# A state-space, expert and feed-forward block: ScalarE fetches the experts' weights, low-rank pairs multiplied out, one projection for B, C and dt, other units

## The chip, the cores and the metric

The kernel runs on one core of a Trainium2 chip. The time is the device time of one execution in microseconds, taken as the median of several runs. A profiled execution gives the trace, whose own time is told beside its span. TensorE (PE; its weight loads are PEld), VectorE (DVE), ScalarE (ACT), GpSimd (POOL) and SyncE (SP) each run a program of their own and meet at semaphores; DMA transfers run beside them.

## The reference, cut to what matters

```python
x = layernorm(x + attn(x));  x = layernorm(x + ffn(x))          # x: 2 x 2048 tokens of 128
attn(x):  h = x + mamba(rmsnorm(x));  return h + moe(rmsnorm(h))
mamba(x):
    xi, z = split(x @ in_proj_w)                                # 256 each
    xi = silu(causal_conv(xi) + conv_b)                         # 4 taps
    dbc = xi @ x_proj_w                                         # 64 (dt) + 16 (B) + 16 (C)
    delta = softplus(dbc[:, :64] @ dt_proj_w + dt_proj_b)
    h_t = exp(delta_t * A) * h_(t-1) + (delta_t * x_t) * B_t    # 16 states for each of 256
    return ((sum_n h_t * C_t) + D_skip * xi) * silu(z) @ out_proj_w
moe(x):  the two best of 8 experts for each token, (silu(x @ Wg) * (x @ Wu)) @ Wd, weighted
ffn(x):
    H = gelu((x @ U1) @ V1 + b1)                                # 128 -> 32 -> 512
    return (H @ U2) @ V2 + b2                                   # 512 -> 32 -> 128
```

All of it is float32.

## The kernel before, in words

The 4096 tokens go through in eight chunks of 512. A chunk passes six stages: **A** (rmsnorm, in_proj, convolution, the projections of B, C and dt), **B** (the scan over 16 states), **C** (out_proj, residual, router, the slots of each token in its experts' lists, a scatter of the tokens to DRAM), **D** and its **tail** (15 tiles of 128 gathered tokens, each with the weights of one expert, 768 KB), **E** (gather, weighted sum, layernorm) and **F** (feed-forward, layernorm). In iteration i, from -1 to 10, A works on chunk i+1, B on i, C and D on i-1, the tail and E on i-2, F on i-3.

Every iteration is written out as 32 units, and each engine's program goes through them in order: what stands in a unit is issued in that unit, on every engine, behind everything written before it. Two tables of numbers set the order. `MISC` names the unit in which TensorE fills the one shared PSUM bank "misc" for each of its users (`F_H0` to `F_H3`, `C_out`, `A_z0` and so on); ScalarE, in `take` (line 574), or VectorE copies it out one unit later, and the next user waits for that copy (`bank_free`). `WHEN` names the units of the other steps.

In every two units VectorE does one state of the scan: for each half of the 256 channels, a product (line 1008) and a scan (line 1016). ScalarE gives the decays (line 587), TensorE spreads B over the partitions (line 773, `pick` against `bc`) and sums h*C (line 836), and POOL multiplies h by C (line 557). Between them run the expert tiles, one every two units. For tile i, in units counted from the chunk's unit 20: in the unit before, TensorE transposes the tokens (line 783) and ScalarE copies them out, `xsT` (line 596). In the even unit TensorE does gate, up and the tile before's down products (lines 792, 803, 814) and ScalarE the tanh of the gate (line 619). In the odd unit VectorE makes `hid` from it (lines 1025 and 1036). The down product is finished in the next even unit, and in the unit behind it ScalarE copies it, `ys` (line 611); SyncE stores it to DRAM.

There are three buffers for the weights of a tile. SyncE's `load_weights` (lines 369 to 378) reads the expert's number from SBUF, waits for the down product of the tile three before, and issues the fetch, four units ahead of the tile.

B, C and dt come from `act_x` by two products: `A_dt` (64 rows, line 950) and `A_BC` (96 rows: B and C in three copies each). ScalarE takes the second into `bc_full` and rounds it to bf16 in `bc`; VectorE's `A_split` (from line 1186) makes the second and third terms, so that three bf16 rows add up to float32 in the product with `pick`. The feed-forward stage goes through the bank seven times behind its transposes: `F_P` (line 901, one 128 by 32 product), `F_H0` to `F_H3` (line 905, 32 by 128), `F_Q` (lines 911 and 914, four 128 by 32), `F_out` (line 920, with b2 as a 33rd row against a row of ones).

## Time and profile before

| | |
|---|---|
| three runs | 1143.98, 1144.79 and 1148.12 us, median 1144.79 |
| the profiled execution | 1150.26 us, its span 1148.5 us |
| PE | 930.6 us busy, 81% of the span, 4488 instructions |
| PEld | 579.8 us, 50% |
| DVE | 825.6 us, 72%, 1257 instructions |
| ACT | 526.5 us, 46%, 1159 instructions |
| POOL | 597.4 us, 52%, 593 instructions |
| DMA | 160.73 MB, mean 140 GB/s |

Busy time is what an engine's instructions took, without those that issue DMAs or handle registers. The 256 products with C (324.3 us) are over half of POOL's busy time, and the 256 scans (327.7 us) two fifths of VectorE's. The page's 40 slices show TensorE at 6 to 9 tenths from the 5th to the 38th, VectorE at 7 to 9 tenths from the 3rd to the 33rd, and all engines lower at both ends, where the pipeline fills and drains. The chain that ended last is spread over many lines of 1% or less, so the page's shares alone name no single wait.

### The profile page before, as it was taken

The numbers are of one execution on the slowest core, as the hardware profiler recorded it, in microseconds if no ns is written. First come the engines' busy times: TensorE is split into PE (matmuls) and PEld (weight loads), VectorE is DVE, ScalarE is ACT, GpSimd is POOL, SyncE is SP. The second block draws the span as 40 slices with busy tenths as digits, with TensorE's granted clock in tenths as the row PEclk, the third lists the DMA queues.
The fourth block names the chain that finished last, engine by engine and source line by source line (L and its number), as shares of the span: only waits on it lengthen the run. The fifth ranks groups of instructions, "written<-read, shape, count | busy, mean of one in ns | idle before, by whom it ended". The sixth has DMA issues, their size and how long they took to land. (4 is left out here: it accounts for less than half of the span.)

```text
span 1148.5 us, 14852 instructions
## 1 busy us (share of the span) xinstructions
PE 930.6 (81%) x4488; PEld 579.8 (50%) x4488; DVE 825.6 (72%) x1257; ACT 526.5 (46%) x1159; POOL 597.4 (52%) x593
## 2 busy tenths in 40 slices
PE   2458677988989999899989998998899778778714
PEld 1123233566555656565556556654656456666601
DVE  2198987988898888878997889788879872432210
ACT  1534633645464646564556456554555324223301
POOL 1164757545666477646864776476655651240051
PEclk9779879989999999999999989999999999878956
DMA  4111113546454554554554446445544554464300
GB/s 122 38 46 56 56 46 103 184 159 207 170 185 143 168 180 138 171 175 163 169 179 148 142 159 204 127 150 174 190 160 145 209 151 132 142 208 142 120 27 10
DMA packets 81537, 160.73 MB, mean 140 GB/s; under 512 B 12337, under 2 KB 55442, under 8 KB 81458
## 3 DMA queue, kind: packets, MB, share of 16 engines
q1 hardware_dynamic: 77362, 151.38, 39.8%
q0 software_dynamic: 4096, 8.40, 2.5%
q8 instruction: 37, 0.61, 0.2%
q14 instruction: 42, 0.34, 0.1%
HBM read 143.35 MB, written 16.38 MB: 139 GB/s over the span
## 5 line engine op out<-in xcount | busy, mean ns | idle before, releaser
L557 POOL TENSOR_TENSOR hc<-h,c_rows 128x512 f32<-128x512 f32 x256 | 324.3, 1282 | 232.9 <-DVE h L1016 167.1
L1016 DVE TENSOR_TENSOR_SCAN h<-decay,carry,bank 128x512 f32<-128x512 f32 x256 | 327.7, 1280 | 25.3 <-ACT decay L587 0.5
L836 PE MATMUL bank<-hc,ident 128*128 128x512 f32 x512 | 268.8, 626 | 7.5 <-POOL hc L557 7.5
L1008 DVE TENSOR_TENSOR bank<-dx,bank 128x512 f32<-128x512 f32 x256 | 177.1, 692 | 14.8 <-PE bank L773 6.2
L587 ACT ACTIVATE decay<-delta,a_neg 128x512 f32<-128x512 f32 x256 | 169.3, 711 | 3.7 <-DVE delta L1198 3.5
L792 PEld LDWEIGHTS bank<-xsT,w_tile 128*128 128x128 f32 x960 | 128.1, 205 | 84.8 <-issue 77.3
L1025 DVE SCALAR_TENSOR_TENSOR th_gate<-th_gate,bank 128x512 f32<-128x512 f32 x120 | 81.3, 677 | 119.7 <-ACT th_gate L619 119.6
L792 PE MATMUL bank<-xsT,w_tile 128*128 128x128 f32 x960 | 143.8, 297 | 23.7 <-DVE th_gate L1025 11.5
L596 ACT ACTIVATE xsT<-bank,w_rms 128x128 f32<-128x128 f32 x120 | 44.1, 367 | 207.5 <-PE bank L783 207.5
L803 PE MATMUL bank<-xsT,w_tile 128*128 128x128 f32 x960 | 136.7, 289 | 0.0
L836 PEld LDWEIGHTS bank<-hc,ident 128*128 128x128 f32 x512 | 90.7, 200 | 89.2 <-issue 64.3
L814 PE MATMUL bank<-w_tile,hid 128*128 128x128 f32 x960 | 130.9, 281 | 1.0 <-DVE hid L1036 1.0
L803 PEld LDWEIGHTS bank<-xsT,w_tile 128*128 128x128 f32 x960 | 127.0, 206 | 0.0
L814 PEld LDWEIGHTS bank<-w_tile,hid 128*128 128x128 f32 x960 | 121.7, 198 | 4.2 <-issue 2.4
L512 POOL DMA_INDIRECT y_sel<-ys_dram,slot x64 | 63.4, 990 | 86.7 <-DMA ys_dram<-ys 68.7
L619 ACT ACTIVATE th_gate<-bank 128x512 f32<-128x512 f32 x120 | 70.9, 591 | 81.9 <-PE bank L792 81.5
L773 PE MATMUL bank<-bc,pick 96*128 96x512 bf16 x128 | 51.3, 401 | 52.6 <-DVE bank L1008 52.6
L1036 DVE TENSOR_TENSOR hid<-th_gate,bank 128x512 f32<-128x512 f32 x120 | 82.7, 689 | 13.1 <-PE bank L803 2.2
L611 ACT ACTIVATE ys<-bank 128x128 f32<-128x128 f32 x120 | 32.8, 273 | 102.9 <-PE bank L814 102.9
L505 POOL DMA_INDIRECT xs_dram<-hn,slot x64 | 62.8, 981 | 32.2 <-issue 15.2
L783 PE MATMUL bank<-ident,xs 128*128 128x128 f32 x120 | 34.4, 287 | 20.5 <-ACT ys L611 19.1
L773 PEld LDWEIGHTS bank<-bc,pick 96*128 96x128 bf16 x128 | 12.9, 101 | 73.0 <-DVE bank L1008 66.1
(160 smaller groups left out, 1020.6 us busy)
## 6 DMA issues: line engine op xcount, KB each, us to landing
w_tile<-in_L_attn_experts SPq DMA_DIRECT2D x120, 768.0 KB, 4.5
c_rows<-c_dram SPq DMA_DIRECT2D x64, 512.0 KB, 5.4
xs<-xs_dram SPq DMA_DIRECT2D x120, 64.0 KB, 4.1
ys_dram<-ys SPq DMA_DIRECT2D x120, 64.0 KB, 4.2
x_in<-in_L_attn_hidden_states SPq DMA_DIRECT2D x8, 256.0 KB, 3.1
out<-y_out SPq DMA_DIRECT2D x8, 256.0 KB, 5.4
xs_dram<-h SPq DMA_DIRECT2D x2, 960.0 KB, 6.4
xs_dram<-hn,slot POOLq DMA_INDIRECT x64
```

Of the source, the lines that this page charges most:

```text
L557: pool.tensor_tensor(out=hc[:, total % NC_BUF, half, :], in0=h[:, total % NHB, half, :], in1=c_rows[:, m % 2, n % 2 * T:(n % 2 + 1) * T], ...
L587: act.activation(decay[:, n % ND, half, :], delta[q][:, half, :], ACT.Exp, scale=a_neg[:, half, n:n + 1]).then_inc(decay_ready, 1)
L619: act.activation(th_gate[:, i % 2, :], g_bank[:, :], ACT.Tanh, scale=0.5).then_inc(th_gate_ready, 1)
L773: pe.matmul(b_bank[:, :], pick[:, n:n + 1].to_broadcast([3 * 2 * NS, P]), bc[s.parity(stage)][:, :], start=True, stop=True).then_inc(b_fil ...
L792: last = pe.matmul(g_bank[:, f * P:(f + 1) * P], w_tile[n % NW][:, 0, f, :], xsT[:, i % 2, :], start=True, stop=True)
L803: last = pe.matmul(up_bank[:, f * P:(f + 1) * P], w_tile[n % NW][:, 1, f, :], xsT[:, i % 2, :], start=True, stop=True)
L814: last = pe.matmul(xy_bank[:, 0:D], hid[:, i % 2, f * P:(f + 1) * P], w_tile[n % NW][:, 2, f, :], start=(f == 0), stop=(f == NQ - 1))
L836: add = pe.matmul(state_bank[half][:, :], ident[:, :], hc[:, s.count(stage, NS, n) % NC_BUF, half, :], start=False, stop=(n == NS - 1))
L1008: dve.tensor_tensor(out=u_bank[:, :], in0=dx[q][:, half, :], in1=b_bank[:, :], op=ALU.mult).then_inc(u_ready, 1)
L1016: dve.tensor_tensor_scan(out=h[:, s.count("B", NS, n) % NHB, half, :], data0=decay[:, n % ND, half, :], data1=u_bank[:, :], initial=carry[ ...
L1025: dve.scalar_tensor_tensor(out=th_gate[:, i % 2, :], in0=th_gate[:, i % 2, :], scalar=1.0, in1=g_bank[:, :], op0=ALU.add, op1=ALU.mult).th ...
L1036: dve.tensor_tensor(out=hid[:, i % 2, :], in0=th_gate[:, i % 2, :], in1=up_bank[:, :], op=ALU.mult).then_inc(hid_ready, 1)
```

## The change

- **Weights**: `load_weights` moves from SyncE to ScalarE, right behind the `ys` copy of tile n, and fetches for tile n+3. The wait for the down product falls away there, since the copy has waited for it. The first three tiles of the first chunk are fetched at its unit 16; those of the other chunks wait for `expert_ready` on ScalarE.
- **Low rank**: in iteration 0, units 14 to 17, U1*V1 and U2*V2 are multiplied out to `w_ffn1` (128 by 512) and `w_ffn2` (512 by 128): 5 transposes, 5 products, 4 ScalarE copies. `F_P` and `F_Q` go. `F_H` reads `w_ffn1` against the transposed tokens. `F_out` becomes 16 products of 128 columns in two halves, on top of one bf16 product that lays down b2, which VectorE has split into three bf16 terms.
- **One projection**: `A_dt` goes; `A_BC` is one 128-row product (three copies of B, one of C, then dt). `pick` and `bc` have 48 rows where they had 96, and `A_split` works on 48, 32, 16 and 16 rows where it had 96, 64, 32 and 32 (its second and third term alone; rows of C are no longer split).
- **Units**: `MISC` and `WHEN` as the diff shows.

```diff
 MISC = {
-    "F_T": 0, "F_P": 1, "F_H0": 2, "C_out": 5, "F_H1": 3, "F_H2": 4, "F_H3": 6, "C_T": 7, "C_router": 8, "C_rank": 10, "F_Q": 12, "A_T": 13, "A_xi0": 15, "A_xi1": 17, "A_z0": 18, "A_z1": 20, "F_out": 19, "A_dt": 21, "A_BC": 22, "A_dd0": 23, "A_dd1": 25,
+    "F_T": 0, "F_H0": 2, "F_H1": 3, "F_H2": 5, "C_out": 4, "F_H3": 6, "C_T": 7, "C_router": 8, "C_rank": 10, "F_out": 13, "A_T": 11, "A_xi0": 16, "A_xi1": 18, "A_z0": 20, "A_z1": 21, "A_BC": 23, "A_dd0": 24, "A_dd1": 25,
 }
...
 WHEN = {
-    "C_last": 0, "C_gate": 2, "B_init": 3, "C_squares": 5, "C_norm": 8, "C_route": 10, "C_choose": 11, "C_expo": 17, "C_slots": 12, "C_weigh": 21, "C_scatter": 13, "E_gather": 21, "E_stats": 29, "F_act": 8, "F_norm": 28, "A_load": 7, "A_squares": 9, "A_norm": 9, "A_silu": 22, "A_one": 22, "A_gate": 22, "A_split": 24, "A_soft": 27, "A_delta": 29, "A_dx": 29, "C_store": 28, "C_rows": 29,
+    "C_last": 0, "C_gate": 2, "B_init": 3, "C_squares": 5, "C_norm": 5, "C_route": 10, "C_choose": 11, "C_expo": 13, "C_slots": 12, "C_weigh": 24, "C_scatter": 12, "E_gather": 21, "E_stats": 29, "F_act": 8, "F_norm": 21, "A_load": 10, "A_squares": 9, "A_norm": 9, "A_silu": 21, "A_one": 22, "A_gate": 22, "A_split": 24, "A_soft": 27, "A_delta": 29, "A_dx": 29, "C_store": 28, "C_rows": 29,
 }
...
             def tile_output(s, stage, g):
+                if s.chunk(stage) == 0 and g == LAG - 4:
+                    for n in range(NW):
+                        load_weights(n)
                 i = tile_at(g, 3)
                 if i is not None:
 
                     wait(act, tile_stored[i % NB], s.count(stage, 16 * NT // NB, 16 * (i // NB)))
                     act.wait_ge(y_filled, s.count(stage, NT, i + 1))
                     act.activation(ys[:, i % NB, :], xy_bank[:, 0:D], ACT.Copy).then_inc(y_taken, 1)
+                    n = s.count(stage, NT, i) + NW
+                    if n < NT * NC:
+                        load_weights(n)
...
+            def load_weights(n):
+
+                c, i = divmod(n, NT)
+                if i < NW:
+                    act.wait_ge(expert_ready, c + 1)
+                expert = act.value_load(tile_expert[c % 2][0:1, i:i + 1], min_val=0, max_val=NE - 1)
+                act.dma_start(w_tile[n % NW][:, :, :, :].unsqueeze(1),
+                              experts[bass.ds(expert, 1), :, :, :, :].rearrange("a p w q n -> p a w q n")).then_inc(weights_loaded[n % NW], 16)
...
+            def turn_low_rank():
+
+                pe.wait_ge(ffn_weights, 16 * N_FFN)
+                pe.transpose(up_bank[0:RANK, 0:P], w_u1[:, :], ident[:, :])
+                for f in range(NQ):
+                    last = pe.transpose(g_bank[0:RANK, f * P:(f + 1) * P], w_u2[:, f, :], ident[:, :])
+                last.then_inc(u_turned, 1)
+
+            def fold_low_rank():
+
+                pe.wait_ge(u_kept, 2)
+                pe.matmul(up_bank[:, :], u1T[:, :], w_v1[:, :], start=True, stop=True)
+                for f in range(NQ):
+                    last = pe.matmul(g_bank[:, f * P:(f + 1) * P], u2T[:, f, :], w_v2[:, :], start=True, stop=True)
+                last.then_inc(folded, 1)
+
+            def down_ffn(part):
+
+                for j in (2 * part, 2 * part + 1):
+                    for f in range(NQ):
+                        last = pe.matmul(misc_tok[:, j, :], h_ffn[:, f, j * P:(j + 1) * P], w_ffn2[:, f, :],
+                                         start=False, stop=(j == NJ - 1 and f == NQ - 1))
+                return last
...
-                        if k == MISC["F_P"]:
-                            bank_free("F_P", s)
-                            pe.matmul(misc[0:RANK, :], w_u1[:, :], x1T, start=True, stop=True).then_inc(misc_filled, 1)
...
-                                pe.matmul(misc[:, :], w_v1[:, f * P:(f + 1) * P], p_ffn[:, :], start=True,
+                                pe.matmul(misc[:, :], w_ffn1[:, f * P:(f + 1) * P], x1T, start=True,
...
-                        if k == MISC["F_Q"] - 1:
-                            bank_free("F_Q", s)
+                        if k == MISC["F_out"] - 1:
+                            bank_free("F_out", s)
+                            pe.matmul(misc_tok, b2_ones[:, :], b2_terms[:, :].unsqueeze(1).to_broadcast([3, NJ, D]),
+                                      start=True, stop=False)
                             pe.wait_ge(h_act, s.count("F", 1, 1))
-                            for f in range(2):
-                                pe.matmul(misc[0:RANK, :], w_u2[:, f, :], h_ffn[:, f, :], start=(f == 0), stop=False)
...
+                            down_ffn(0)
+                        if k == MISC["F_out"]:
+                            down_ffn(1).then_inc(misc_filled, 1)
...
                             for half in range(NH):
-                                last = pe.matmul(misc[0:3 * 2 * NS, :], w_bc[:, half, :, :], act_x[:, half, :],
+                                last = pe.matmul(misc[:, :], w_proj[:, half, :], act_x[:, half, :],
                                                  start=(half == 0), stop=(half == NH - 1))
```

How the change moves instructions, at three places.

**ScalarE, about units 10 to 13 of a steady iteration.** `ys` is the copy of a tile's down product, `xsT` that of the next tile's tokens. Before:

```order
L619 ACTIVATE th_gate<-bank 128x512
L611 ACTIVATE ys<-bank 128x128
L596 ACTIVATE xsT<-bank,w_rms 128x128
L574 ACTIVATE q_ffn<-bank 32x512
L587 ACTIVATE decay<-delta,a_neg 128x512 x2
```

With the change (line 601 reads the expert's number, 602 issues the fetch):

```order
L625 ACTIVATE th_gate<-bank 128x512
L614 ACTIVATE ys<-bank 128x128
L601 TENSOR_LOAD tile_expert
L601 ISA x2
L602 ISA
L602 DMA w_tile<-in_L_attn_experts 128x1536
L587 ACTIVATE xsT<-bank,w_rms 128x128
L578 ACTIVATE decay<-delta,a_neg 128x512 x2
```

Five instructions stand between `ys` and `xsT` of every tile now, and the copy of `F_Q` (`q_ffn`) is gone.

**TensorE, units 4 to 6.** Line 864 is `C_out` before (901 after), 905 is `F_H` before (940 after). Before:

```order
L773 MATMUL bank<-bc,pick 128x512
L905 MATMUL bank<-narrow,w_v 128x512
L836 MATMUL bank<-hc,ident 128x512
L783 MATMUL bank<-ident,xs 128x128
L836 MATMUL bank<-hc,ident 128x512
L864 MATMUL bank<-w_out,gated 128x128 x8
L792 MATMUL bank<-xsT,w_tile 128x128 x4
```

With the change:

```order
L782 MATMUL bank<-bc,pick 128x512
L901 MATMUL bank<-w_out,gated 128x128 x8
L869 MATMUL bank<-hc,ident 128x512
L792 MATMUL bank<-ident,xs 128x128
L869 MATMUL bank<-hc,ident 128x512
L940 MATMUL bank<-shifted_columns,w_ffn 128x512
L801 MATMUL bank<-xsT,w_tile 128x128 x4
```

`C_out`, whose bank VectorE takes in unit 5 now, stands one unit earlier, and `F_H2` in its old place.

**POOL, units 12 to 21 of a steady iteration** (`xs_dram` is the scatter of the tokens, `y_sel` the gather, `rstd_b` and `y_out` the normalisation of stage F). Before:

```order
L505 DMA xs_dram<-hn,slot 1920x128 x4
L557 TENSOR_TENSOR hc<-h,c_rows 128x512 x6
L512 DMA y_sel<-ys_dram,slot 128x128 x2
L453 TENSOR_TENSOR var<-mv,one 128x4
L455 TENSOR_TENSOR var<-var,eps 128x4
L457 TENSOR_TENSOR rstd_b<-var,power 128x4
L461 TENSOR_TENSOR y_out<-y_out,mv 128x512
L465 TENSOR_TENSOR y_out<-y_out,rstd_b 128x512
L512 DMA y_sel<-ys_dram,slot 128x128 x2
```

With the change:

```order
L496 DMA xs_dram<-hn,slot 1920x128 x2
L444 TENSOR_TENSOR var<-mv,one 128x4
L446 TENSOR_TENSOR var<-var,eps 128x4
L448 TENSOR_TENSOR rstd_b<-var,power 128x4
L452 TENSOR_TENSOR y_out<-y_out,mv 128x512
L456 TENSOR_TENSOR y_out<-y_out,rstd_b 128x512
L548 TENSOR_TENSOR hc<-h,c_rows 128x512 x6
L503 DMA y_sel<-ys_dram,slot 128x128 x4
```

Stage F's normalisation stood among the gathers, in unit 21; now it stands right behind the scatter, in unit 15, ahead of three states' products with C.

## Rows read from the trace of the kernel before

**Rows 1.** Windows of five chunks with every stage at work: length, busy us (instructions), clock, DMA.
```profile
sum 589.60, PE 539.94 PEld 345.04 DVE 506.60 ACT 318.28 POOL 363.33; mean PE 107.99 PEld 69.01 DVE 101.32 ACT 63.66 POOL 72.67
```

**Rows 2.** VectorE's waits, 239.4 to 829 us: total us, times, longest us.
```profile
DVE th_gate L1025 <- ACT th_gate L619: 35.5, 30, 2.5
DVE th_z L1186 <- ACT bc L684: 7.3, 4, 2.7
DVE sums L1163 <- PE bank L864: 4.5, 4, 1.1
DVE act_x L1181 <- ACT work L574: 4.4, 3, 1.5
```

**Rows 3.** Timeline of one chunk, units 6, 7 and 17: start, us, [idle before <-releaser].
```profile
493.58 0.69 DVE L1163 TENSOR_TENSOR sums<-bank,x_in 128x512 f32<-128x512 f32 x1 [1.12 <-PE bank L864]
...
494.30 0.31 ACT L578 ACTIVATE hn<-sums 128x128 f32<-128x128 f32 x1 [1.65 <-DVE sums L1163]
...
496.19 0.69 DVE L1025 SCALAR_TENSOR_TENSOR th_gate<-th_gate,bank 128x512 f32<-128x512 f32 x1 [1.92 <-ACT th_gate L619]
...
532.35 0.69 DVE L1025 SCALAR_TENSOR_TENSOR th_gate<-th_gate,bank 128x512 f32<-128x512 f32 x1 [1.71 <-ACT th_gate L619]
```

**Rows 4.** TensorE's wait behind the copy of B, C, 239.4 to 829 us.
```profile
PE bank L962 <- ACT th_z L574: 11.1, 5, 4.3
```

**Rows 5.** Groups by line, whole span: shapes xcount | busy us, mean ns | idle before.
```profile
L905 PE MATMUL bank<-narrow,w_v 32*128 32x512 f32 x64 | 40.9, 722 | 6.4 <-ACT work L574 5.7 <-ACT narrow L574 0.7
...
L950 PE MATMUL bank<-act_x,w_x 128*64 128x512 f32 x32 | 17.2, 664 | 1.5 <-ACT gate_z L574 0.7
...
L911 PE MATMUL bank<-work,w_u 128*32 128x512 f32 x32 | 16.9, 655 | 3.4 <-ACT work L699 2.8 <-ACT place L574 0.6
...
L864 PE MATMUL bank<-w_out,gated 128*128 128x128 f32 x128 | 16.2, 280 | 2.3 <-ACT work L574 2.3
L914 PE MATMUL bank<-work,w_u 128*32 128x512 f32 x32 | 15.4, 605 | 0.0
...
L920 PE MATMUL bank<-w_v,q_ffn 33*128 33x128 f32 x64 | 9.2, 285 | 1.3 <-ACT q_ffn L574 0.7
```

**Rows 6.** SyncE's fetch of an expert's weights: duration ns min/median/max, and DMA to landing.
```profile
L373 SPq TENSOR_LOAD <-tile_expert x120: 263/312/1073, 193.2 to 1073.8; - x120
...
L377 SPq DMA_DIRECT2D w_tile<-in_L_attn_experts x120: 342/343/358, 194.1 to 1078.0; - x120
...
DMA to landing us min/median/max: 4.1/4.5/7.0
```

**Rows 7.** ScalarE's wait before xsT: the whole span, then 940 to 1092 us.
```profile
ACT xsT L596 <- PE bank L783: 207.5, 120, 7.1
...
ACT xsT L596 <- PE bank L783: 20.9, 23, 2.5
```

**Rows 8.** The line of act_x (duration ns min/median/max), and one of them in the timeline.
```profile
L1181 DVE SCALAR_TENSOR_TENSOR act_x<-work x16: 668/692/3712, 27.0 to 778.4; 128x512 f32<-128x512 f32 x16
...
533.73 3.71 DVE L1181 SCALAR_TENSOR_TENSOR act_x<-work 128x512 f32<-128x512 f32 x1
...
534.40 1.27 POOL L557 TENSOR_TENSOR hc<-h,c_rows 128x512 f32<-128x512 f32 x1
```

**Rows 9.** Timeline of the prologue.
```profile
36.48 3.67 PE L950 MATMUL bank<-act_x,w_x 128*64 128x512 f32 x4 [0.69 <-ACT gate_z L574]
...
44.32 0.59 ACT L574 ACTIVATE th_z<-bank 96x512 f32<-96x512 f32 x1 [2.59 <-POOL gate_z L536]
```

**Rows 10.** Timeline of the end: the last gathers and the last chunk.
```profile
1094.48 0.21 POOL L453 TENSOR_TENSOR var<-mv,one 128x4 f32<-128x4 f32 x1
...
1098.45 1.03 POOL L512 DMA_INDIRECT y_sel<-ys_dram,slot  x1 [0.16 <-issue]
...
1116.53 1.91 PE L901 MATMUL bank<-shifted_columns,w_u 128*32 128x512 f32 x2 [0.69 <-ACT shifted_columns L574]
...
1132.54 3.59 PE L911 MATMUL bank<-work,w_u 128*32 128x512 f32 x4 [2.81 <-ACT work L699]
```

More of the change, by code:

```diff
@@ L178, in build @@
         gate_z = [sb(f"gate_z{q}", [P, NH, T]) for q in range(2)]
-        dt_in = narrow
-        bc = [sb(f"bc{q}", [3 * 2 * NS, T], BF16) for q in range(2)]
-        bc_full = th_z[0:3 * 2 * NS, 0, :]
-        bc_rest = th_z[0:3 * 2 * NS, 1, :]
-        bc_rest2 = tokens[0:3 * 2 * NS, :, :].rearrange("p j d -> p (j d)")
+        bc = [sb(f"bc{q}", [3 * NS, T], BF16) for q in range(2)]
+        projected = th_z[:, 0, :]
+        b_rest = th_z[0:3 * NS, 1, :]
+        b_rest2 = tokens[0:NS, :, :].rearrange("p j d -> p (j d)")
         dt_raw = work[:, 0:NH, :]
@@ L405, in iteration @@
                             sp.dma_start(xs[:, i % NB, :], xs_dram[q][i * P:(i + 1) * P, :]).then_inc(tile_loaded[i % NB], 16)
-                        i = tile_at(g, -4)
-                        if i is not None:
-                            load_weights(s, stage, i)
                         i = tile_at(g, 3)
@@ L634, in stage_f @@
                     take("F_T", s, x1T, misc[:, :])
-                if k == TAKE["F_P"]:
-                    take("F_P", s, p_ffn[:, :], misc[0:RANK, :])
                 for f in range(NQ):
@@ L639, in stage_f @@
                         take(f"F_H{f}", s, h_ffn[:, f, :], misc[:, :], func=ACT.Identity, bias=b_v1[:, f:f + 1])
-                if k == TAKE["F_Q"]:
-                    take("F_Q", s, q_ffn[0:RANK, :], misc[0:RANK, :])
             def stage_a(s, k):
@@ L772, in spread_b @@
                 wait(pe, u_ready, s.count(stage, NS * NH, n * NH))
[L773 removed]
+                pe.matmul(b_bank[:, :], pick[:, n:n + 1].to_broadcast([3 * NS, P]), bc[s.parity(stage)][:, :],
                           start=True, stop=True).then_inc(b_filled, 1)
@@ L842, in iteration @@
                 for k in range(UNITS):
+                    if s.i0 == 0 and k == 14:
+                        turn_low_rank()
+                    if s.i0 == 0 and k == 16:
+                        fold_low_rank()
                     if s.has("B") and k == WHEN["B_init"]:
@@ L945, in iteration @@
                                           stop=True).then_inc(misc_filled, 1)
-                        if k == MISC["A_dt"]:
-                            bank_free("A_dt", s)
+                        if k == MISC["A_BC"]:
+                            bank_free("A_BC", s)
                             pe.wait_ge(act_x_ready, s.count("A", NH, NH))
                             for half in range(NH):
-                                last = pe.matmul(misc[0:R, :], w_x[:, half, 0:R], act_x[:, half, :],
-                                                 start=(half == 0), stop=(half == NH - 1))
-                            last.then_inc(misc_filled, 1)
-                        if k == MISC["A_BC"]:
-                            bank_free("A_BC", s)
-                            for half in range(NH):
-                                last = pe.matmul(misc[0:3 * 2 * NS, :], w_bc[:, half, :, :], act_x[:, half, :],
+                                last = pe.matmul(misc[:, :], w_proj[:, half, :], act_x[:, half, :],
                                                  start=(half == 0), stop=(half == NH - 1))
@@ L961, in iteration @@
                                 bank_free(f"A_dd{half}", s)
-                                pe.matmul(misc[:, :], w_dt[:, half * P:(half + 1) * P], dt_in[:, :], start=True,
+                                pe.matmul(misc[:, :], w_dt[P - R:P, half * P:(half + 1) * P], projected[P - R:P, :], start=True,
                                           stop=True).then_inc(misc_filled, 1)
@@ L994, in _, with split_b2 @@
                                   op0=ALU.mult).then_inc(skip_made, 1)
+            def split_b2():
+                dve.wait_ge(b2_loaded, 16)
+                dve.tensor_copy(b2_terms[:, :], b2_rest[:, :]).then_inc(b2_step, 1)
+                dve.wait_ge(b2_step, 1)
+                dve.tensor_tensor(out=b2_rest[:, :], in0=b2_rest[:, :], in1=b2_terms[:, :], op=ALU.subtract).then_inc(b2_step, 1)
+                dve.wait_ge(b2_step, 2)
+                dve.tensor_copy(b2_terms[0:2, :], b2_rest[0:2, :]).then_inc(b2_step, 1)
+                dve.wait_ge(b2_step, 3)
+                dve.tensor_tensor(out=b2_rest[0:1, :], in0=b2_rest[0:1, :], in1=b2_terms[0:1, :],
+                                  op=ALU.subtract).then_inc(b2_step, 1)
+                dve.wait_ge(b2_step, 4)
+                dve.tensor_copy(b2_terms[0:1, :], b2_rest[0:1, :]).then_inc(b2_step, 1)
             def advance(s, n):
@@ L1207, in iteration @@
                         dve.wait_ge(stats2_ready, s.count("F", NJ, NJ))
+                    if s.i0 == 0 and k == 15:
+                        split_b2()
                     if s.has("B") and k % 2 == 0:
```

84 lines of the change are left out of this document (40 added, 44 removed).

## The prediction

> **What bounds the kernel now.** I read the page's engine shares first, then the windows of the five chunks in which every stage has work (239.4 to 829.0 us), then VectorE's waits in that stretch, then the timelines of single units, and last the fetch, the start and the end. In those 589.60 us, 117.9 a chunk, TensorE is busy for 539.94 and VectorE for 506.60 [rows 1]: 92% and 86%, neither of them full, each at times waiting for the other. ScalarE (54%) and POOL (62%) have room on the average. VectorE's largest waits are short and many [rows 2]: 35.5 us for the tanh of the gate, 7.3 at the split of B and C, 4.5 for `C_out`, 4.4 for the two products that make `act_x`; 51.7 us in all, or 10.3 a chunk. The timeline shows how one arises: VectorE gets `C_out` 1.12 us late, so ScalarE's squares start 1.65 late, so the tanh behind them is late, and VectorE waits 1.92 for it [rows 3]. In unit 17 it waits 1.71 for another tanh. So what the change frees on TensorE counts only in units where VectorE waits for it; elsewhere VectorE sets the pace. The weights bound nothing: a fetch lands 4.5 us after its issue at the median [rows 6] and is issued four units, some 15 us (4/32 of 117.9), ahead of its use.
>
> **The change, part by part.** The sum runs against the profiled execution, 1150.26 us, of which the span is 1148.5; it stands 5.5 above the median of the runs, 1144.79.
>
> TensorE, per chunk, from the groups by line [rows 5] over 8 chunks. Removed: `F_P` about 1.2 (a 512-column product with what surrounds it), `F_Q` 16.9/8 + 15.4/8 = 4.0, `F_out` 9.2/8 = 1.15, `A_dt` 17.2/8 = 2.15; 8.5 in all. Added: `F_out` as 16 products of 128 columns, for which I take twice what `C_out`'s 8 take, 16.2/8, so 4.05, and at most 0.6 for the bf16 product, whose like is not in the trace (0.72 is the 512-column float32 one). Net -3.85 a chunk. `F_H` with 128 rows in place of 32 keeps its 512 columns, 0.72 a product: nothing. ScalarE loses three copies of 0.59 [rows 9] a chunk.
>
> 1. *Prologue.* `A_dt` takes TensorE 3.67 us from 36.48 on, and the copy of B and C behind it starts at 44.32, having waited 2.59 for the z gate [rows 9]. With one product less the chain to the first scan is shorter by about that product: **-3.6** (0 if the gate alone sets it).
> 2. *Multiplying out*, once, in chunk 0, where both ends of the engines still idle: nine products of about 0.28 and one of 0.72 on TensorE [rows 5], four copies of 0.59 on ScalarE [rows 9], five small steps on VectorE. At most the 2.4 us of copies lie on a path: **+1.5** (0 to 2.4).
> 3. *Five steady chunks.* The split stands behind five small steps of `C_weigh` now, and with half the rows; of its wait 5.3 of 7.3 goes. `act_x` stays one unit behind its `xi`, but both stand where TensorE has less: -4.4, all of it [rows 2]. Of the tanh waits: unit 5, -0.2; unit 7, where the squares no longer wait for a late `C_out`, -1.3 of 1.92; unit 11, +0.4; unit 17, where `F_Q` and `F_out` no longer press, all of 1.71 [rows 3]. That is -2.8 a chunk, -14.0 of the 35.5. Against it: `C_out` stands in the unit right ahead of its take and waits longer, +3.5. POOL's normalisation of F, 4.0 us from 1094.48 to 1098.45 [rows 10], goes ahead of three states' products with C; two products of 1.27 [rows 8] are the slack of VectorE's buffers, so 1.3 is left, in four chunks +5.2. ScalarE's issue, below, +2.5. Sum **-12.5**. TensorE's wait behind the copy of B and C, 11.1 us in five chunks [rows 4], lies where VectorE has its densest work, and I cost its going at nothing; if that cover were gone, up to 11 would come back.
> 4. *Chunks 1 and 7*, in which stages are still missing: half the rate of the five, 2.5 each: **-2.5** for both.
> 5. *The drain*, tiles alone: F's normalisation leaves the gathers' chain, -4.0 [rows 10]; `F_P` and `F_Q` leave TensorE, -2.0; ScalarE's issue +3.5. **-2.5.**
> 6. *The end*: `F_P` (1.91, with 0.59 for its copy) is gone from the last chunk's chain, and half a microsecond where 16 products stand in place of `F_Q`, 3.59 [rows 10], and `F_out`: **-3.0.**
>
> *ScalarE's issue.* SyncE's fetch is a load of 312 ns, an issue of 342 [rows 6] and register work between them: about 0.95 us, of which the trace shows no case on ScalarE. There it stands between `ys` and `xsT` of every tile; behind that `xsT` wait the decays, the tanh of the next gate, and TensorE's gate product. Before `xsT` ScalarE idles 207.5 us over 120 tiles, 1.73 each [rows 7], so 0.95 fits in the mean gap; in the drain's 20.9 over 23, 0.91 each, it just fills it. Gaps differ, so some tiles pay: I take 6 us, spread as 2.5 + 3.5 above. The ends: 0 if it hides everywhere; at 2.0 us an issue, 120 times 0.27 over the mean gap, 32, and a little for uneven gaps, 37. The added wait (`expert_ready`, for a chunk's first three tiles) stands well behind the slots that it waits for: nothing. SyncE loses the fetch with its wait, and its loads and stores go no later. The fetch goes out three units ahead, some 11 us, for a landing of 4.5 at the median and 7.0 at most [rows 6]: nothing in steady state; in the drain, with shorter units, a few tiles have no slack left.
>
> The sum: -3.6 + 1.5 - 12.5 - 2.5 - 2.5 - 3.0 = **-22.6**, so 1127.7 in a profiled execution, and **1122** by the median.
>
> **A rule against it.** One `act_x` product of VectorE took 3.71 us, where the median is 0.69, with a product with C of 1.27 under way on POOL [rows 8]. The Trainium skill, page "SBUF — State Buffer", section "Who interferes with whom", says that a VectorE instruction with two SBUF inputs contends with a GpSimd instruction that reads SBUF, and that the second to issue is blocked until the first is through; the row agrees that VectorE is held, but for longer than the one product shown. Were each of the 14 `act_x` products of seven chunks held for one product, 14 times 1.27, 18 us would come on top and the time be 1140. By the long row it is 3.0 each: rival C.
>
> **The rivals.**
> - *A, more of it goes.* Many of the waits are links of a chain, the 1.92 hanging on the 1.65 and that on the 1.12 [rows 3]. If the shift of `C_out` and `F_out` breaks it, nearly all of the 51.7 us [rows 2] goes and not 23.7: some -28 more, with chunks 1 and 7 in proportion -39: about 1083. Against: TensorE is at 92% [rows 1], and much of the tanh's wait is that.
> - *B, the issue is longer than its gap (slower).* From about 1.8 us an issue, just over the mean gap of 1.73 [rows 7], each tile's `xsT`, tanh and gate product shift, and the gain is gone; at 2.0 the 37 stand against a gain of 28.6 without the issue: 1153; at 2.5, 120 times 0.77, 92, of which TensorE's own slack may hide a third, 61: 1177. For it: the load took up to 1.07 on SyncE [rows 6]. Against: its median there is 0.31.
> - *C, VectorE and POOL collide.* The `act_x` products stand in units 18 and 20 now, where POOL works off, back to back, the products that its normalisation has put off. Each that is caught costs 3.71 - 0.69 = 3.0 [rows 8]; 14 in seven chunks are 42, less the 3.0 of the one shown, +39: 1161; half of them, 1140. Some 8 caught take all the gain. For it: POOL is 4.0 us late just there. Against: the row's median is 0.69, so most go free now.
> - *D, the change frees what nobody waits for.* VectorE's own work is hardly less than 506.60 us [rows 1]; if its waits only move, say from unit 17 to units 13 and 24, item 3 keeps ScalarE's 2.5 alone and item 4 goes: -3.6 + 1.5 + 2.5 - 2.5 - 3.0 = -5.1, 1140.
>
> **How the numbers follow.** Forecast 0.60, A 0.13, B 0.08, C 0.15, D 0.04. Under 0.5% of 1144.79, 5.7 us, a measurement of this kernel can't tell a difference from none: the band is 1139.1 to 1150.5. Faster: most of the forecast (0.57), A (0.13), the lighter part of C (0.07): 0.77. Same: a poor forecast (0.03), D (0.04), the middle of C (0.05): 0.12. Slower: B (0.08), the rest of C (0.03): 0.11. The range, 1095 to 1143, takes in the bounds of items 1 to 3, D, C up to half, and leaves out B, full C and the far end of A.
>
> **What would show it.** Right: the waits at the split and at `act_x` under 2 us each in five chunks; the tanh's wait near 20; about 1 us of fetch between `ys` and `xsT`, and the idle before `xsT` down to some 100 us; the end's chain shorter by `F_P`. Wrong: a fetch of over 1.7 us on ScalarE (B); rows of `act_x` above 2 us in most chunks (C); a wait for `C_out` above 3 us a chunk; TensorE waiting for weights at most tiles. A steady chunk of 118 us as before, with other waits in it, would overturn the forecast most surely.

## The result and the profile after

The changed kernel takes **1090.11 us** (median of 4 runs, 1089.89 to 1093.36) against 1145.98 for the kernel before: a ratio of 0.952, with a 95% interval of 0.949 to 0.955, so 56 us less by the medians. 1122 was forecast, with a range from 1095: right in sign, 2.4 times too small, and below the range. The profiled execution has a span of 1088.6 us instead of 1148.5.

From the page of the changed kernel, the span, TensorE's share and VectorE's:

```profile
span 1088.6 us, 15044 instructions
...
PE 896.4 (82%) x4591; PEld 580.0 (53%) x4591; DVE 814.7 (75%) x1263; ACT 514.1 (47%) x1139; POOL 597.3 (55%) x593
```

Its five steady chunks run from 234.4 to 798.2 us, 563.8 us where they were 589.6. The windows of that stretch, to be held against [rows 1]:

```profile
sum 563.80, PE 522.22 PEld 345.50 DVE 500.20 ACT 310.16 POOL 362.46; mean PE 522.22 PEld 345.50 DVE 500.20 ACT 310.16 POOL 362.46
```

and VectorE's waits in it, in the columns of [rows 2]:

```profile
DVE th_gate L1062 <- ACT th_gate L625: 21.6, 25, 1.4
DVE sums L1200 <- PE bank L901: 9.3, 5, 1.9
DVE bank L1045 <- PE bank L782: 2.3, 4, 0.8
DVE act_x L1218 <- ACT work L565: 1.5, 4, 0.4
```

The tanh's wait fell by 13.9 us, the split's from 7.3 to none that the view lists, `act_x`'s by 2.9; the wait for `C_out` grew by 4.8. That is some 19 us less of waiting. VectorE's busy time fell by 6.4. Together they are what the stretch lost, 25.8 us, as they must be: on every engine busy and idle time fill the stretch (TensorE's fell by 17.7 and 8.1). So the sum names no cause. Nor does a longer busy time always cost anything: in e18, below, VectorE is busy for 8.7 us more in a stretch of the same length, because the record of an instruction that is held can cover a wait.

Where the 59.9 us of the span went, by the timelines. Scan start is the first scan's start; a chunk runs from its first scan to the next chunk's; the drain from the last scan's end to the end of the span.

| | before | after | difference | forecast |
|---|---|---|---|---|
| scan start | 58.2 | 56.4 | -1.8 | -3.6 |
| chunk 0 | 79.8 | 79.8 | 0.0 | +1.5 |
| chunks 1 and 7 | 213.1 | 203.3 | -9.8 | -2.5 |
| chunks 2 to 6 | 589.6 | 563.8 | -25.8 | -12.5 |
| drain and end | 207.8 | 185.3 | -22.5 | -5.5 |

So two stretches missed: the steady chunks by half, the drain by three quarters.

### The profile page after: what moved, and what is told of

The parts are those of the page before. It is cut to its first block and busy times, and to the rows that moved or that the text cites. A ratio compares the mean times of both kernels' runs of the same rounds, so it can differ in the third digit from the quotient of the medians.

```text
span 1088.6 us, 15044 instructions
## 1 busy us (share of the span) xinstructions
PE 896.4 (82%) x4591; PEld 580.0 (53%) x4591; DVE 814.7 (75%) x1263; ACT 514.1 (47%) x1139; POOL 597.3 (55%) x593
## 5 line engine op out<-in xcount | busy, mean ns | idle before, releaser
L869 PE MATMUL bank<-hc,ident 128*128 128x512 f32 x512 | 274.8, 637 | 5.2 <-POOL hc L548 4.7
L801 PEld LDWEIGHTS bank<-xsT,w_tile 128*128 128x128 f32 x960 | 124.3, 196 | 68.4 <-issue 62.1
L801 PE MATMUL bank<-xsT,w_tile 128*128 128x128 f32 x960 | 132.4, 282 | 20.9 <-ACT xsT L587 9.7
L587 ACT ACTIVATE xsT<-bank,w_rms 128x128 f32<-128x128 f32 x120 | 44.1, 368 | 214.3 <-PE bank L792 214.3
L869 PEld LDWEIGHTS bank<-hc,ident 128*128 128x128 f32 x512 | 86.4, 200 | 83.7 <-issue 61.5
L823 PE MATMUL bank<-w_tile,hid 128*128 128x128 f32 x960 | 127.7, 276 | 1.5 <-DVE hid L1073 1.5
L812 PE MATMUL bank<-xsT,w_tile 128*128 128x128 f32 x960 | 128.9, 278 | 0.0
L823 PEld LDWEIGHTS bank<-w_tile,hid 128*128 128x128 f32 x960 | 118.0, 193 | 5.0 <-DVE hid L1073 2.6
L812 PEld LDWEIGHTS bank<-xsT,w_tile 128*128 128x128 f32 x960 | 119.1, 195 | 0.0
L782 PE MATMUL bank<-bc,pick 48*128 48x512 bf16 x128 | 51.1, 400 | 55.5 <-DVE bank L1045 55.3
L614 ACT ACTIVATE ys<-bank 128x128 f32<-128x128 f32 x120 | 32.8, 274 | 104.3 <-PE bank L823 104.3
L444 POOL TENSOR_TENSOR ms<-ss,per_d 128x4 f32<-128x4 f32 x16 | 3.4, 210 | 113.4 <-ACT hn L569 61.8
L782 PEld LDWEIGHTS bank<-bc,pick 48*128 48x128 bf16 x128 | 11.9, 93 | 92.7 <-DVE bank L1045 74.4
```

Of the source, the lines that this page charges most:

```text
L801: last = pe.matmul(g_bank[:, f * P:(f + 1) * P], w_tile[n % NW][:, 0, f, :], xsT[:, i % 2, :], start=True, stop=True)
L812: last = pe.matmul(up_bank[:, f * P:(f + 1) * P], w_tile[n % NW][:, 1, f, :], xsT[:, i % 2, :], start=True, stop=True)
L823: last = pe.matmul(xy_bank[:, 0:D], hid[:, i % 2, f * P:(f + 1) * P], w_tile[n % NW][:, 2, f, :], start=(f == 0), stop=(f == NQ - 1))
L869: add = pe.matmul(state_bank[half][:, :], ident[:, :], hc[:, s.count(stage, NS, n) % NC_BUF, half, :], start=False, stop=(n == NS - 1))
```

## The experiments

Theory 1 was that units and TensorE's work carry the gain, and the fetch nothing; its rival (theory 2), that the fetch does. Eight kernels put one of the four parts alone into the kernel before, or took one back out of the changed kernel. Where F_P, F_Q or the dt projection stay in with the new units, they need units of their own, which the expectations name. POOL's normalisation of F stands two units behind `F_out` in all of them, so it moves with it: to 17 in e3 and e6, to 14 in e4 and e5, to 21 in e9 and e10. All ratios below are to the kernel before, with their 95% intervals; "steady" are chunks 2 to 6 of one profiled execution, which is good to some microseconds only (below, e12 has 571.8 where 564 or less was due).

**e1, the fetch alone.** Edit on the kernel before: SyncE's `load_weights` and its call go, and

```diff
+                    n = s.count(stage, NT, i) + NW
+                    if n < NT * NC:
+                        load_weights(n)
```

stands behind ScalarE's `ys` copy, with the change's `load_weights`.

> The kernel before, with nothing changed but the fetch of the weights, on ScalarE behind the output copy. Theory 1 (units and TensorE's work carry the gain, the fetch is worth nothing): steady chunks as before; in the drain the first tiles' weights lie ready, -2, and each tile pays 0.3 us for the issue, +5; so 1143 to 1150. Theory 2 (the fetch on SyncE held up the token loads and stores queued behind it, so the fetch carries the gain): under 1130, most of it in the drain, whose length falls from 208 to under 195.

**e2, the fetch taken back**: the same lines the other way on the changed kernel.

> The changed kernel with the fetch back on SyncE, four units ahead. Theory 1: 1086 to 1094, the drain's tiles 0.3 us shorter each, its first tile 2 us later. Theory 2: over 1103.

Measured: e1 1152.8 us, ratio 1.0065 (1.0035 to 1.0094), slower by 7 and above both forecasts; steady 598.1, drain 207.2. e2 1097.21, ratio 0.958 (0.952 to 0.964), between the two forecasts; steady 569.3, drain 182.3. Theory 2 falls: without the move 47 of the 56 us stay. Its own worth isn't settled: it cost 7 us alone, and the changed kernel is 7 us quicker with it, an amount at which the intervals touch. In the drain it costs 3.0 us by this pair, but nothing by two others: 207.2 in e1 beside 207.8 before, and 184.4 in e8 beside 184.6 in e11 (both below), which differ by the fetch alone. What a tile pays there ScalarE's queue shows:

```profile
982.08 0.28 ACT L614 ACTIVATE ys<-bank 128x128 f32<-128x128 f32 x1 [1.19 <-PE bank L823]
...
982.76 0.36 ACTq L602 DMA_DIRECT2D w_tile<-in_L_attn_experts  x1
...
983.22 0.37 ACT L587 ACTIVATE xsT<-bank,w_rms 128x128 f32<-128x128 f32 x1 [0.87 <-PE bank L792]
```

in the changed kernel's timeline, and in that of the kernel before

```profile
1026.98 0.28 ACT L611 ACTIVATE ys<-bank 128x128 f32<-128x128 f32 x1 [1.19 <-PE bank L814]
...
1027.80 0.37 ACT L596 ACTIVATE xsT<-bank,w_rms 128x128 f32<-128x128 f32 x1 [0.54 <-PE bank L783]
```

From `ys`'s end (982.36) to `xsT` 0.86 us instead of 0.54: a fetch takes 0.86 us on ScalarE, and a tile in the drain pays 0.32 of it.

**e3, the units alone** (edit: the two tables of the change, with `"F_P": 1, "F_Q": 13, "F_out": 15, "A_dt": 22`) and **e4, the units taken back** (the old tables, with `"F_out": 12`).

> The kernel before with the units of the change alone (F_P stays in unit 1, F_Q is in 12 and 13, F_out in 15, the dt projection in 22). Theory 1a (the place of a step decides, since VectorE's waits are chained): about 1115 to 1128, five steady chunks of 570 to 578 us instead of 590. Theory 1b (TensorE's 3.9 us less a chunk decide): 1137 to 1148, since nothing is removed.

> The changed kernel with the units of the kernel before (F_out, which takes F_Q's place, in 11 and 12). Theory 1a: 1108 to 1122. Theory 1b: under 1100.

Measured: e3 1131.52, ratio 0.987 (0.981 to 0.992), steady 591.0, drain 196.6: between the two forecasts. e4 1116.83, ratio 0.975 (0.968 to 0.982), steady 581.6, drain 188.5: as theory 1a has it. In the steady chunks neither theory stands: the units alone give nothing there, all the other parts without them 8.0, both 25.8. In e3 TensorE waits for the copy of F_out, by its waits in the steady chunks:

```profile
PE bank L933 <- DVE y_out L1235: 10.6, 4, 2.7
```

since the shared bank's next user, A_xi0, stands in 16, one unit behind F_out. That was this experiment's own placing, so e9 repeats it with F_out in 19.

**e5 and e6, the fold; e7 and e8, the one projection**, each alone and taken back.

> The kernel before with the low-rank pairs multiplied out and nothing else (old units; F_out in 11 and 12, SyncE's fetch, two projections). From the first four runs: the new units alone left the five steady chunks at 591.0 us, all parts but the units at 581.6, so TensorE's relief and the units need each other. Theory 3 (relief is F_P and F_Q): steady chunks 582 to 586, drain 188 to 192, since the earlier runs with them folded have 182 to 189; 1122 to 1130 in all. Rival (relief is A_dt): steady 588 to 591, drain under 198 all the same; 1134 to 1140.

> The changed kernel with F_P and F_Q back (units 1, 12 and 13; F_out in 15). Theory 3: steady chunks 582 to 590, drain 193 to 198; 1115 to 1130. Rival: steady 564 to 570, drain 193 to 198; 1098 to 1106.

> The kernel before with the one projection alone. Theory 3: steady chunks 584 to 588 (the split's wait and its collision with POOL, which took 1.5 us a record for 0.7), the scan starts up to 3.6 us sooner, drain as before, 207; 1136 to 1142. Rival: steady 580 to 583; 1128 to 1135.

> The changed kernel with the two projections back (dt in unit 22, B and C in 23; 96 rows in the split). Theory 3: steady chunks 568 to 574, drain as changed, 185; 1096 to 1104. Rival: steady 580 to 590; 1106 to 1118.

Edit of e5, with `F_P` and `F_Q` out of the bank's list and `"F_out": 12`:

```diff
-                                pe.matmul(misc[:, :], w_v1[:, f * P:(f + 1) * P], p_ffn[:, :], start=True,
+                                pe.matmul(misc[:, :], w_ffn1[:, f * P:(f + 1) * P], x1T, start=True,
...
+                            down_ffn(0)
+                        if k == MISC["F_out"]:
+                            down_ffn(1).then_inc(misc_filled, 1)
```

and of e7:

```diff
-                                last = pe.matmul(misc[0:3 * 2 * NS, :], w_bc[:, half, :, :], act_x[:, half, :],
+                                last = pe.matmul(misc[:, :], w_proj[:, half, :], act_x[:, half, :],
```

| | us | ratio (95%) | steady | drain |
|---|---|---|---|---|
| e5 fold alone | 1126.74 | 0.983 (0.976 to 0.989) | 583.6 | 192.5 |
| e6 fold back | 1123.72 | 0.981 (0.976 to 0.986) | 587.5 | 198.2 |
| e7 projection alone | 1141.83 | 0.997 (0.994 to 1.000) | 591.2 | 211.1 |
| e8 projections back | 1095.71 | 0.959 (0.953 to 0.965) | 568.3 | 184.4 |

Theory 3 holds for e5 and e6, e8 agrees with it, and e7's steady chunks lie above both forecasts: one projection is worth 3 us alone and 6 with the rest. The four parts alone (fetch, units, fold, projection) make +8.5, -12.8, -18.3 and -3.2 us, -25.8 in all, by the medians; together they make -56. Half of the gain is in the combination.

**e9, e10, e11: the combination.** e9 is e3, and e10 e6, with `"F_out": 19`; e11 is fold and units without the other two.

> The new units alone once more, with F_out in 19, where the kernel before has it, instead of 15. In the first such run TensorE waited 10.6 us in four of the steady chunks for the copy of F_out, and state 8 of the scan took 11.9 us against 9.4. If that collision hid what the units are worth: state 8 back to 9.4 or less, steady chunks 578 to 583 and 1115 to 1122. If the units are worth nothing in the steady chunks while F_P and F_Q are there: 588 to 592 again, 1128 to 1134.

> The changed kernel with F_P, F_Q and F_out (in 19) as before. If the fold's share in the steady chunks is what it takes off TensorE, 4 us in the units where VectorE waits, and the earlier 587.5 was the collision in 15: 573 to 579, 1106 to 1112. If F_Q in 12 and 13 is what costs: 584 to 588, 1118 to 1124.

> Fold and new units, with SyncE's fetch and two projections: the two parts that need each other, alone. If they carry nearly all: steady chunks 570 to 575, drain 182 to 186, 1097 to 1104. If the fetch and the one projection are needed as well: steady over 578, 1106 or more.

Measured: e9 1140.68, ratio 0.996 (0.994 to 0.999), steady 586.1; e10 1132.44, 0.987 (0.984 to 0.990), steady 586.9; e11 1097.5, 0.958 (0.955 to 0.962), steady 565.2, drain 184.6. So fold and units carry 46 of the 56 us. The times of e9 and e10 lie above all their forecasts, though the collision is gone (state 8 takes 5.8 us in e9 where it took 11.9 in e3): their drains, 207.8 and 206.4, are 11.2 and 8.2 longer than those of e3 and e6. With F_out in 19 the normalisation is in 21 again, and what that costs e13 shows.

**e12: the predicted price of POOL's normalisation.** It leaves 127 of 128 columns without the normalisation of F, and so takes some 1.7 of its 4.0 us away:

```diff
-                        normalize(s, "F", y_out, mv2, rstd_b, rstd_b_ready, y_out, centred2, y_out_ready)
+                        normalize(s, "F", y_out[:, :, 0:1], mv2, rstd_b, rstd_b_ready, y_out[:, :, 0:1], centred2, y_out_ready)
```

> The changed kernel with POOL's normalisation of stage F on one column of each 128 instead of all (the other 127 columns go out without it), which takes about 1.7 of its 4.0 us away. The prediction's term (+5.2 in the steady chunks, since products with C come late behind it): 558 to 560 in the steady chunks, 1083 to 1086. If nobody waits for those products: 563 to 565, and only the drain and the end shorter by 1.7 each, 1085 to 1089.

Measured: 1091.65, ratio 0.952 (0.949 to 0.955), no change, and above both forecasts; steady 571.8. The term of +5.2 does not show: a shorter normalisation in unit 15 gains nothing.

**e13 and e14: its place.** One line on POOL, `k == TAKE["F_out"] + 1` (15 in the changed kernel, 21 in the one before), becomes 21 in the changed kernel and 25 in the one before.

> The changed kernel with POOL's normalisation of F back in unit 21, among the gathers and ahead of the z gate; nothing else. Theory 4 (it holds up the z gate, so the copy of B and C, so VectorE's split): state 12 11 to 12.5 us instead of 8.9, steady chunks 574 to 580, gathers 3.8 longer in the drain; 1101 to 1110. The prediction's own view (it costs 5.2 where it stands now, and the wait behind the copy of B and C costs nothing): steady 558 to 564.

> The kernel before with POOL's normalisation of F in unit 25 instead of 21, behind the z gate and the gathers; nothing else. Theory 4: state 12 8.5 to 10 us instead of 11.7, steady chunks 575 to 582, and the last gathers 3.8 sooner; 1125 to 1134. The prediction's view: no change in the steady chunks, 1139 to 1143.

Measured: e13 1116.26, ratio 0.978 (0.973 to 0.982), **26 us slower than the changed kernel by this line alone**; steady 582.5, drain 192.1: theory 4, and more than it forecast. e14 1135.74, ratio 0.993 (0.990 to 0.995); steady 584.4, drain 202.8: between the two forecasts. Units 21 to 24 of one chunk of e13, by its timeline:

```profile
541.52 0.22 POOL L444 TENSOR_TENSOR var<-mv,one 128x4 f32<-128x4 f32 x1
...
544.31 1.04 POOL L456 TENSOR_TENSOR y_out<-y_out,rstd_b 128x512 f32<-128x512 f32 x1
...
545.75 1.28 DVE L1053 TENSOR_TENSOR_SCAN h<-decay,carry,bank 128x512 f32<-128x512 f32 x1
...
547.53 5.24 DVE L1144 SCALAR_TENSOR_TENSOR weight<-chosen_w,rdenom 128x8 f32<-128x8 f32 x1
...
547.82 2.50 POOL L527 TENSOR_TENSOR gate_z<-th_z,gate_z 128x512 f32<-128x512 f32 x2
...
550.26 2.48 POOL L548 TENSOR_TENSOR hc<-h,c_rows 128x512 f32<-128x512 f32 x2
550.35 0.60 ACT L565 ACTIVATE th_z<-bank 128x512 f32<-128x512 f32 x1 [5.39 <-POOL gate_z L527]
550.98 0.63 ACT L684 ACTIVATE bc<-th_z 48x512 bf16<-48x512 f32 x1
...
552.70 0.68 DVE L1223 TENSOR_TENSOR th_z<-th_z,bc 48x512 f32<-48x512 f32 x1
```

and the same place in the changed kernel:

```profile
540.33 2.50 POOL L527 TENSOR_TENSOR gate_z<-th_z,gate_z 128x512 f32<-128x512 f32 x2
...
542.78 2.50 POOL L548 TENSOR_TENSOR hc<-h,c_rows 128x512 f32<-128x512 f32 x2
...
543.50 1.28 DVE L1053 TENSOR_TENSOR_SCAN h<-decay,carry,bank 128x512 f32<-128x512 f32 x1
543.60 0.60 ACT L565 ACTIVATE th_z<-bank 128x512 f32<-128x512 f32 x1 [0.89 <-PE bank L977]
...
544.23 0.63 ACT L684 ACTIVATE bc<-th_z 48x512 bf16<-48x512 f32 x1
...
545.66 0.17 DVE L1144 SCALAR_TENSOR_TENSOR weight<-chosen_w,rdenom 128x8 f32<-128x8 f32 x1
545.74 0.68 DVE L1223 TENSOR_TENSOR th_z<-th_z,bc 48x512 f32<-48x512 f32 x1
```

The normalisation in 21 holds back POOL's z gate, and ScalarE's copy of B and C waits 5.39 us for that. `bc`, which the split reads, is done at 551.61, 4.58 us after the last scan ahead of it (547.03); in the changed kernel it is done at 544.86, 0.08 after (544.78). By the timelines these delays make 14.2 us in the five steady chunks of e13 and 1.9 in those of the changed kernel. No list of VectorE's waits shows them in e13, because its records cover the time: the gate and the next products with C run back to back, and VectorE's instruction on 8 elements a row, whose record begins just before theirs, ends with the last of them (552.77): 5.24 us in place of 0.17. Windows of 229.5 to 812.0 us in e13:

```profile
sum 582.50, PE 533.63 PEld 350.50 DVE 515.94 ACT 310.00 POOL 363.82; mean PE 533.63 PEld 350.50 DVE 515.94 ACT 310.00 POOL 363.82
```

VectorE's busy time is 15.7 us longer than in the changed kernel (515.94 - 500.20), but that is not a loss beside the late copy. The split could not begin before 551.61, and it began 1.09 us after that, where it begins 0.88 after it in the changed kernel. So the late copy, which is theory 4, makes 12.3 of the 18.7 us; the rest was not taken apart (in this stretch the granted clock is 0.97 in e13 and 1.00 in the changed kernel). The Trainium skill, page "SBUF — State Buffer", section "Who interferes with whom", says that a VectorE instruction with two SBUF inputs contends with a GpSimd one that reads SBUF, and that the order of issue decides which of them blocks. The trace agrees that VectorE is held, but by its records VectorE's instruction came first, by 0.29 us, and it was held through all four products of the gate and C, 4.98 us in two records.

e14's gain is small because the normalisation in 25 meets the next step there: state 12 of the scan (first scan to the next state's first, median of chunks 3 to 6) fell from 11.7 to 7.8 us, state 13 grew from 8.1 to 11.5.

**e15: F_out late; e16: the fold back, with F_Q and F_out early.** e15 does the changed kernel's 16 products in one piece in 19 (hidden values in a buffer of their own) and the normalisation in 25; e16 has `"F_P": 1, "F_Q": 12, "A_T": 13, "F_out": 14`.

> The changed kernel with F_out in one piece in unit 19 (its 16 products after A_xi1, on hidden values in a buffer of their own) and POOL's normalisation of F in 25, clear of the z gate. If F_out's early place is what the fold buys: states 8 to 10 21 to 23 us instead of 18.6, state 7 back to 5.4, state 12 9 to 10; steady chunks 572 to 580, drain 192 or more; 1105 to 1118. If TensorE's time is what it buys: steady 562 to 567.

> The changed kernel with F_P and F_Q back, F_Q in 11 and 12, A_T in 13, F_out in 14, one unit earlier than in the first such run, so that its copy is done before A_xi0 in 16. If the place is what counts: states 8 to 10 18 to 20 us, steady chunks 566 to 574, drain 193 to 198, 1103 to 1112. If TensorE's time counts: steady 580 to 588, 1117 to 1124.

Measured: e15 1117.81, ratio 0.977 (0.972 to 0.981), steady 588.5, drain 184.7. e16 1112.02, ratio 0.973 (0.969 to 0.977), steady 574.9, drain 198.2. State by state, us:

| state of the scan | 2 | 7 | 8 | 9 | 10 | 12 | 13 |
|---|---|---|---|---|---|---|---|
| before | 7.6 | 5.4 | 9.4 | 5.5 | 8.1 | 11.7 | 8.1 |
| after | 9.6 | 7.4 | 5.4 | 5.5 | 7.7 | 8.9 | 7.7 |
| e13, normalisation in 21 | 9.6 | 7.4 | 5.4 | 5.6 | 7.7 | 13.2 | 8.1 |
| e15, F_out in 19 | 9.6 | 5.4 | 5.4 | 7.9 | 10.5 | 8.7 | 10.6 |
| e16, F_P and F_Q back | 10.3 | 7.1 | 5.7 | 5.7 | 7.7 | 9.8 | 7.7 |

e16 is the answer to e6: with the early places, a kernel with F_P and F_Q has over half of the steady gain (574.9 between 589.6 and 563.8); what is left, 11 us there (by one profile each) and 13 in the drain, is the fold's own. e15 shows the other half: F_out late costs 2.4 in state 9 and 2.8 in state 10 and gives back 2.0 in state 7. Its 2.9 in state 13 go with the normalisation in 25, as in e14, so e15 prices the two moves together. It differs in drain by no more than 1, so the fold's 13 us there come with F_P and F_Q themselves.

**e17 and e18: what the change left.** `"C_out": 3, "F_H1": 4`, and `"C_weigh": 19`, on the changed kernel.

> The changed kernel with C_out in unit 3 and F_H1 in 4. If the 9.3 us that VectorE waits for C_out set the pace there: state 2 8 us instead of 9.6, or the take in unit 4 in place of 5 just moves the long state, steady chunks 556 to 562, 1082 to 1087. If TensorE is full there: the wait moves to the next tanh, 563 to 567, 1089 to 1094.

> The changed kernel with C_weigh in unit 19 instead of 24. If its steps in 24 only use time in which the split would wait for the copy of B and C: state 12 as now, state 9 one us longer, steady 565 to 569, 1090 to 1096. If they hold up the split: steady 557 to 562, 1083 to 1088.

Measured: e17 1093.97, ratio 0.956 (0.954 to 0.957); e18 1094.08, ratio 0.957 (0.952 to 0.961). Neither beats the changed kernel. In e17 state 2 fell from 9.6 to 7.9 and state 3 rose from 5.7 to 8.0; in e18 states 12 and 10 fell by 0.6 and 1.3, 9 and 13 rose by 1.7 and 0.8. The wait of 9.3 us for `C_out` only moves: in e17 it is 3.1, and the tanh's is 32.4 where it was 21.6. e18 has one thing more, by its windows of 232.8 to 797.2 us:

```profile
sum 564.40, PE 526.37 PEld 348.82 DVE 508.87 ACT 310.30 POOL 364.61; mean PE 526.37 PEld 348.82 DVE 508.87 ACT 310.30 POOL 364.61
```

VectorE is busy for 8.7 us more than in the changed kernel (508.87 against 500.20), and the stretch is as long: the tanh's wait fell by 5.0 (21.6 to 16.6), and those for `act_x` and for the spread of B, 1.5 and 2.3, went.

## Why the prediction was wrong

**The step that failed in the steady chunks** is the one on POOL: "goes ahead of three states' products with C ... +5.2", together with the line that cost TensorE's wait behind the copy of B and C [rows 4] "at nothing" because VectorE has its densest work there. The sign was wrong. Out of unit 21 the normalisation no longer delays the z gate, and with that the copy of B and C for which both VectorE's split and TensorE wait; e12 finds no price in unit 15, and e13 one of 18.7 us in unit 21. TensorE's wait behind the copy, 11.1 us before and none in the changed kernel's list, is 5.7 in e13. The density of VectorE's work was taken for cover, but that work stands behind the same copy. How much of 18.7 the old place cost in the kernel before isn't settled: `C_weigh` stood elsewhere there, and e14, in which state 12 fell by 3.9 us, could only move the normalisation on to another collision.

The prediction also costed VectorE's own durations at no change, and they fell by 6.4 us. Most of it is the split, whose durations in the kernel before are

```profile
L1186 DVE TENSOR_TENSOR th_z<-th_z,bc x8: 686/1670/1683, 45.6 to 801.2; 96x512 f32<-96x512 f32 x8
```

with a median of 1.67 us, and in the changed kernel

```profile
L1223 DVE TENSOR_TENSOR th_z<-th_z,bc x8: 673/678/1665, 42.2 to 773.0; 48x512 f32<-48x512 f32 x8
```

0.68, on the same 512 columns; in the steady chunks its five records took 7.7 us and take 3.4. It begins behind the steps of `C_weigh` now, and so behind POOL's run of products (at 545.74, where they end at 545.28), not in it. That is the place of `C_weigh` and not of the normalisation: with the normalisation back in 21 (e13) the split's five records still take 3.4, and with `C_weigh` ahead of it in 19 (e18) 6.0. A minimum of 0.69 beside a median of 1.67 was a sign that the prediction passed over, but what it cost isn't shown, since in e18 the longer records made no longer stretch.

**The waits came as summed, or close**: the tanh -13.9 (forecast -14.0), the split -7.3 (-5.3), `act_x` -2.9 (-4.4), `C_out` +4.8 (+3.5). With 6.4 from VectorE's durations and without the two terms that did not come, POOL's +5.2 and ScalarE's +2.5, the sum would have been -26.6 (-12.5 - 5.2 - 2.5 - 6.4). That ScalarE's term is not there rests on one profile, e2, whose steady chunks take 569.3 with the fetch on SyncE. That the sum comes out near -25.8 proves no cause, as the result says. The idle time ahead of `xsT`, which was to fall to some 100 us, is 214.3 where it was 207.5: the fetch's instructions stand in it and are not counted as busy. *Chunks 1 and 7*, scaled from the steady sum, missed with it: -9.8 for -2.5.

**The step that failed in the drain** is its size for F_P and F_Q, "-2.0" and "-3.0". e16 has a drain of 198.2 against 185.3 with the fold: 13 us, where 5.0 was forecast. Windows of the two drains, of e16 and of the changed kernel (behind the window its length, then TensorE's busy time; the granted clock stands third from the end):

```profile
909.00:1107.20 198.20, 132.04 (x737) 96.10 (x737) 54.26 (x143) 54.03 (x112) 50.29 (x61) 0.82 0.37 119
```

```profile
903.30:1088.60 185.30, 119.06 (x782) 98.57 (x782) 53.93 (x142) 50.86 (x106) 50.29 (x61) 0.85 0.39 127
```

By lines, F's products behind the transposes take 37.7 us in e16 and 32.8 in the changed kernel: 4.9, which is the forecast. What the prediction left out is what stands around them. TensorE's waits ahead of these products are 12.5 and 8.3 us; of such waits the prediction had one copy of 0.59 at the end. And the same 607 products of the tiles take 96.8 and 90.0 us, while the waits ahead of them are 22.1 and 26.1. These are 4.2 and 2.8 us more, 11.9 of the 13 in all.

The tiles' products take longer where the clock is lower. In the kernel before TensorE waits 1.09 us for the copy of a hidden block, and the tile behind it has 1.91 us for a product that takes 1.06 in the changed kernel, near the ratio of its two levels, 1.2 and 2.4 GHz:

```profile
1047.69 2.07 PE L905 MATMUL bank<-narrow,w_v 32*128 32x512 f32 x2 [1.09 <-ACT work L574]
...
1051.55 1.91 PE L803 MATMUL bank<-xsT,w_tile 128*128 128x128 f32 x8
```

against, in the changed kernel,

```profile
998.08 1.13 PE L940 MATMUL bank<-shifted_columns,w_ffn 128*128 128x512 f32 x2 [1.26 <-ACT work L565]
...
999.93 1.06 PE L812 MATMUL bank<-xsT,w_tile 128*128 128x128 f32 x8
```

The changed kernel waits longer there, 1.26 us, and keeps the higher level, so this wait alone doesn't bring the clock down. Nor does the mean clock alone make the 13 us: the drains of e6 and e11 have the same 0.83, and take 198.2 and 184.6. The rest of the drain's 22.5 is the normalisation (6.8 in e13, where 4.0 was forecast) and, the other way, the fetch (+3.0 after e2, forecast +3.5, and nothing by the other two pairs); the last 3 to 6 us no single run explains.

*The prologue* gave 1.8 of its 3.6. `A_dt` is not seen to be it: with it and the new units the scan starts at 54.2 to 54.6 (e3, e8, e9, e11), without it at 54.2 to 56.4; with the old units at 55.3 without it (e7), but at 56.0 with it too (e5), where the kernel before has 58.2. What moved the start is open. *Multiplying out* shows by chunk 0: with the new units 76.3 to 77.8 us in the five runs without it and 78.4 to 79.9 in the nine with it, some 2 us, inside the bound of 2.4, and hidden in the result by what the units gave there.

**The rivals.** A, with 1083, came nearest in time, but by luck: it says that nearly all of VectorE's waits go, and the tanh's stayed at 21.6 us, as forecast. (Its -39 takes chunks 1 and 7 at the full rate; at the half rate of item 4 it is -34, so 1088.) B is out, the issue takes 0.86 us. C didn't come: the ten `act_x` records of the steady chunks take 10.7 us where they took 12.7, so the 18 us of the rule that the prediction set against itself are not there either. D is out: 56 us is not 5.

## What to carry to other kernels

An instruction of an engine that the table of shares calls idle enough can still set the pace, by what it puts off in its own queue: here five small steps on POOL put off the z gate, and with it a copy on ScalarE and two engines that needed that copy. When work is taken off one engine, ask what it lets the other engines do in another place; here F_P and F_Q themselves were worth 22 us (e16), and the early place of a normalisation on another engine 26 (e13), a place that `F_out`'s early unit gave it. Read the minimum beside the median of each group: a median of twice the minimum was a collision here that no view of waits listed. But don't add such time up as a loss. The record of a held instruction can cover a wait, as in e13, where 5.24 us of work hid a copy that came 4.58 us late, and then a longer busy time costs nothing, as in e18.

## What the runs showed of the hardware

A VectorE instruction of 0.17 us that began 0.29 us before POOL's products, while POOL was at a gather's issue (546.85 to 547.80), ended only with the fourth of them, 5.24 us later (e13). In the next chunk another, of 0.22 us, that began 0.13 us behind POOL's first product (at 665.70) took 4.90. A fetch with its address from SBUF occupied ScalarE for 0.86 us, with nothing else of it in the way; by its rows the load is 0.28 and the issue 0.35:

```profile
L601 ACTq TENSOR_LOAD <-tile_expert x120: 277/281/468, 176.2 to 1023.7; - x120
...
L602 ACTq DMA_DIRECT2D w_tile<-in_L_attn_experts x120: 343/349/390, 177.0 to 1024.4; - x120
```
